# Last stage of a graph-and-experts kernel: the multiplication by c on VectorE in place of GpSimd, and two of sixteen tiles as plain float32

## The chip, the cores and the metric

The kernel runs on one core of one Trainium2 chip. The metric is device time in microseconds of one execution.

## The reference

Two layers, each a graph step over a dense 8192 x 8192 matrix `adj` and a mixture of 8 experts, on 8192 rows of 128 features, all float32. The last stage of the kernel computes the second graph product and the second mixture:

```python
x = x + adj_norm(adj) @ (layernorm(x) @ weight) + bias      # 8192 x 8192 by 8192 x 128
h = relu(einsum('td,edh->teh', layernorm(x), W1) + b1)      # 8 experts, 256 hidden
y = einsum('teh,ehd->ted', h, W2) + b2
x = x + einsum('td,ted->t', ...)                            # combine, top 2 of 8 gate weights
```

The gate weights (called c) are at least zero, so relu(z + b) * c is the same as relu((z + b) * c).

## The kernel before

A matrix product with float32 accuracy is done as three products in a reduced float32 form: both factors are split into a high part (a rounded copy) and a low part (the rest), and high by high, high by low and low by high are summed in PSUM. A product of two unsplit float32 tensors is one matmul in the program, and two records in the trace.

The last stage goes over 16 panels of 512 result rows. A panel has 16 steps (t), one for each 512 x 512 tile of `adj` (1 MB, 128 partitions x 2048). Three panels are in work at once, at the same step t: tiles of panel p (`gnn`), the chain of panel p-1 (scaling, layernorm, gate logits, top 2, weights c, their turn and their way over DRAM), and the experts of panel p-2 (`z` and `y`; a chunk s is one half of one expert's hidden units, 16 in all, one per step). The first two panels have no experts; after the 16th, two more passes have experts and no tiles. All queues are written out by hand, in the same order of steps on each engine:

- SyncE loads tile t into a ring of four buffers (`raw3`, L1274) once the tile four before it is split; stores c to DRAM (L1277) and loads it back, broadcast to all partitions, for one expert at a time (`load_c`, L1265, into `cb1`); SyncE runs some steps ahead of the other engines, so it stands at step 1 of the next pass, waiting for `ct`, when ScalarE copies `ct` out at step 13.
- ScalarE rounds tile t+1 to its high part in two halves (`split`, L1301), rounds the hidden layer of chunk t (`round_h`, L1313) and makes the hidden layer of chunk t+2 from PSUM with bias and relu (`relu`, L1307).
- GpSimd multiplies that hidden layer by c (L1359), nothing else.
- VectorE takes the low part of tile t+1 (two subtractions, L1370), the low part of the hidden layer of chunk t (`rest_h`, writes hL, L1375), and the small work of the chain in steps 2 to 6, 8, 10 and 11 (L1384 to L1454, L66 to L93).
- TensorE does the 12 matmuls of tile t (L1512 to L1514), then in steps 1, 7 and 12 turns (transposes) and in step 9 the logits, then z of chunk t+3 (3 matmuls, L1521 to L1523), then y of chunk t (3 matmuls, L1534 to L1536; at step 0 a bias matmul in front, L1532). z of a chunk needs the PSUM bank of the chunk two before; y needs hL.

The trace gives names of the program to the tensors: `raw`, `hi`, `lo`, `h`, `hH`, `hL`, `cb`, `ct`; every PSUM tensor is a `bank`. The first stage of the kernel (not touched) also has tiles done as plain float32, in L619.

Of the kernel before, what the change touches and what calls it, by code (L numbers as in the profile page):

```python
# [27 lines left out]
P = 128  # L28
N = 8192
# [7 lines left out]
EPS = 1e-5  # L37

RING3 = 4
SPARE3 = 2  # L40
RING1 = SPARE3 + 4

# [53 lines left out]
def program(nc, x, adj_tiles, w_gnn0, bias_gnn0, router_t, w1_0, b1_0, w2_0, b2_0,  # L96
# [14 lines left out]
    with ExitStack() as keep:  # L111
# [5 lines left out]
        def sem(name):  # L117
            return keep.enter_context(nc.semaphore(name))
# [104 lines left out]

        with ExitStack() as st:
            sb = maker(st)
            gH = sb("gH", [P, N], F32R)
            gL = sb("gL", [P, N], F32R)
# [24 lines left out]
            if3 = sb("if3", [P, BPP, E])  # L252
            m13 = sb("m13", [P, BPP, E])
            m23 = sb("m23", [P, BPP, E])
            ex3 = sb("ex3", [P, BPP])
            c3 = sb("c3", [P, BPP, E])
# [821 lines left out]
                turn_y(1, PANELS)  # L1078


        n2_ready = sem("n2_ready")
        xb_biased = sem("xb_biased")
        n2_turned = sem("n2_turned")
# [10 lines left out]
        with nc.Block() as block:  # L1094
# [11 lines left out]
            def _(act):  # L1106
                for p in range(PANELS + 1):
# [5 lines left out]
                    if p >= 1:  # L1113
                        q = p - 1
                        act.wait_ge(support_done, q + 1)
                        if q >= 4:
                            act.wait_ge(gL_done, q - 3)
                            act.wait_ge(xb_done, q - 3)
                        for b in range(BPP):
                            blk = q * BPP + b  # L1120
                            ins = nc.scalar.activation(gf[:, q % 4, b * P:(b + 1) * P],
                                                       bank[4 + q % 2][:, b * P:(b + 1) * P], ACT.Copy,
                                                       scale=dinv[:, blk:blk + 1])
                        ins.then_inc(g_scaled, 1)
                        act.wait_ge(g_scaled, q + 1)
                        nc.scalar.activation(gH[:, q * W:(q + 1) * W], gf[:, q % 4, :], ACT.Copy).then_inc(gH_done, 1)

            @block.gpsimd
            def _(pool):
                for p in range(PANELS + 2):  # L1130
# [5 lines left out]
                    if p >= 2:  # L1136
                        q = p - 2
                        pool.wait_ge(gH_done, q + 1)
                        nc.gpsimd.tensor_tensor(gL[:, q * W:(q + 1) * W], gf[:, q % 4, :],
                                                gH[:, q * W:(q + 1) * W].bitcast(F32), ALU.subtract  # L1140
                                                ).then_inc(gL_done, 1)

            @block.vector
# [51 lines left out]


        hi3_done = sem("hi3_done")
        lo3_done = sem("lo3_done")
        split3_used = sem("split3_used")
        o_copied = sem("o_copied")  # L1200
# [16 lines left out]
        relu_done = sem("relu_done")  # L1217
        scaled3 = sem("scaled3")
        hH3_done = sem("hH3_done")
        hL3_done = sem("hL3_done")  # L1220
# [35 lines left out]
        with nc.Block() as block:  # L1256
            @block.sync
            def _(sp):
# [10 lines left out]
                def panel(p, odd, tiles, chain, ffn, fin, ahead):  # L1269
                    for t in range(PANELS):  # L1270
                        if tiles and not (isinstance(p, int) and p == 0 and t < RING3 - 1):

                            sp.wait_ge(lo3_done, p * (2 * PANELS) + (2 * t + 2))
                            sp.dma_start(raw3[:, t % RING3, :], adj_tile(p, t)).then_inc(raw3_in[t % RING3], 16)  # L1274
                        if ffn and t == 1:
                            sp.wait_ge(ct3_ready, p - 1)
# [19 lines left out]
            def _(act):  # L1296
                def split(p, t):
                    for h in range(2):
                        act.wait_ge(raw3_in[t % RING3], (p * 4 + (t // RING3 + 1)) * 16)
                        act.wait_ge(split3_used, p * 32 + (2 * t + h + 1))  # L1300
                        nc.scalar.activation(hi3[:, (2 * t + h) % 4, :], raw3[:, t % RING3, h * HALF:(h + 1) * HALF],  # L1301
                                             ACT.Copy).then_inc(hi3_done, 1)

                def relu(c, s):
                    act.wait_ge(z3_done, c * S + (s + 1))
                    act.wait_ge(hL3_done, c * S + (s + 1))
                    nc.scalar.activation(h1[:, s % 4, :], ZB[s % 2][:], ACT.Relu, bias=b1s1[:, s // 2, s % 2:s % 2 + 1]  # L1307
                                         ).then_inc(relu_done, 1)

                def round_h(c, s):  # L1310
                    act.wait_ge(scaled3, c * S + (s + 9))
                    act.wait_ge(y3_done, c * S + (s + 1))
                    nc.scalar.activation(hH1[:, s % 2, :], h1[:, s % 4, :], ACT.Copy).then_inc(hH3_done, 1)  # L1313

                def panel(p, odd, tiles, chain, ffn, fin, ahead):
                    c = p - 1
                    for t in range(PANELS):
# [11 lines left out]
                            act.wait_ge(shifted3, p * 1)  # L1329
                            nc.scalar.activation(ex3[:], ex3[:], ACT.Exp).then_inc(exp3_done, 1)  # L1330
                        if ffn:
                            round_h(p - 2, t)
                        if ffn and t + 2 < S:
                            relu(p - 2, t + 2)
                        if chain and t + 2 >= S:
                            relu(c, t + 2 - S)
                        if chain and t == 0:
                            act.wait_ge(split3_used, p * 32 + 4)
# [6 lines left out]

                act.sem_inc(o_copied, 1)
                act.sem_inc(y3_copied, 1)
                act.sem_inc(relu_done, 4)
                split(0, 0)
                over_panels(act, panel)  # L1350

            @block.gpsimd
            def _(pool):
                pool.sem_inc(scaled3, 8)
                with pool.Fori(0, PANELS) as c:
                    for s in range(S):
                        pool.wait_ge(relu_done, c * S + (s + 5))
                        pool.wait_ge(cb3_in[(s // 2) % 4], (c * 2 + (s // 8 + 1)) * 16)
                        nc.gpsimd.tensor_tensor(h1[:, s % 4, :], h1[:, s % 4, :], cb1[:, (s // 2) % 4, :], ALU.mult  # L1359
                                                ).then_inc(scaled3, 1)  # L1360

            @block.vector
            def _(v):
                ch = Chain(v, dve3)

                def split(p, t):
                    for h in range(2):
                        v.wait_ge(hi3_done, p * 32 + (2 * t + h + 1))
                        slot = (2 * t + h) % 4
                        nc.vector.tensor_tensor(lo3[:, slot, :], raw3[:, t % RING3, h * HALF:(h + 1) * HALF],  # L1370
                                                hi3[:, slot, :].bitcast(F32), ALU.subtract).then_inc(lo3_done, 1)

                def rest_h(c, s):
                    v.wait_ge(hH3_done, c * S + (s + 1))
                    nc.vector.tensor_tensor(hL1[:, s % 2, :], h1[:, s % 4, :], hH1[:, s % 2, :].bitcast(F32),  # L1375
                                            ALU.subtract).then_inc(hL3_done, 1)

                def finish(p, f, odd):

# [76 lines left out]
                def panel(p, odd, tiles, chain, ffn, fin, ahead):  # L1456
# [3 lines left out]
                    for t in range(PANELS):  # L1460
# [28 lines left out]
                    if chain:  # L1489
                        assert ch.n == CHAIN3, ch.n  # L1490

                v.sem_inc(lo3_done, 8)
                v.sem_inc(hL3_done, 4)
                v.sem_inc(out_stored, 16)
# [4 lines left out]
            @block.tensor  # L1499
            def _(pe):  # L1500
                def gnn(p, t, odd):
                    for h in range(2):
                        unit = (2 * t + h) % 4
                        pe.wait_ge(lo3_done, p * 32 + (2 * t + h + 9))
                        if t == 0 and h == 0 and not (isinstance(p, int) and p < 2):
                            pe.wait_ge(o_copied, p * 1)
                        for b in range(2):
                            blk = slice((t * BPP + 2 * h + b) * P, (t * BPP + 2 * h + b + 1) * P)
# [112 lines left out]
```

## Time and profile before

| | before |
|---|---|
| median of 3 runs | 2809.89 us (2808.26 to 2812.26) |
| the profiled execution | 2813.18 us |
| its span, first to last instruction | 2811.4 us |
| mean granted TensorE clock | 0.964 of full speed |
| busy, share of the span: TensorE matmuls | 91% |
| VectorE | 87% |
| ScalarE | 50% |
| GpSimd | 54% |

Engines in the rows: PE is TensorE's matmuls, PEld its weight loads, DVE VectorE, ACT ScalarE, POOL GpSimd, SP SyncE (SPq its queue of transfers). Shares are means over stages with different limits; the last stage is the last 1245 us. Matmuls overlap in the pipeline, so their rate is read from their starts and not from their durations.

### The profile page before, as it was taken

What the parts mean: (1) busy time and instruction counts of PE and PEld (TensorE: products, weight loads), DVE (VectorE), ACT (ScalarE), POOL (GpSimd) and SP (SyncE); (2) the same over time, 40 slices, a digit from 0 to 9 for tenths busy, and PEclk for the clock granted to TensorE, in tenths of its full rate; (3) what the DMA queues carried; (4) which work ended last, traced back from release to release, by engine and by line L of the source; (5) the groups of instructions that cost most, each with busy time, mean ns of one, the idle gap of its engine ahead of it and who ended that gap; (6) DMA issues with size and microseconds to landing.
All of it is one profiled execution on the core that took longest, in us unless ns stands there. A gap on an engine that the chain in (4) does not pass through costs nothing. (4 is left out here: it accounts for less than half of the span.)

```text
span 2811.4 us, 38601 instructions
## 1 busy us (share of the span) xinstructions
PE 2545.4 (91%) x11485; PEld 1904.8 (68%) x11485; DVE 2455.2 (87%) x4300; ACT 1410.4 (50%) x1842; POOL 1523.1 (54%) x943
## 2 busy tenths in 40 slices
PE   3999999999999999659994799999999999999997
PEld 2666766767676777646663677777777777777775
DVE  7888888888888888968779899999999999999986
ACT  3222222223222232137774676676666667766765
POOL 1888688687868775438775113333333333333335
PEclk8999999999999999669997899999999999999998
DMA  6777677677767763125552787777677767777742
GB/s 231 263 264 266 245 266 264 247 266 255 265 249 265 256 248 106 35 66 150 138 148 80 282 333 246 263 252 255 247 261 251 254 251 253 256 258 257 260 173 60
DMA packets 203020, 631.52 MB, mean 225 GB/s; under 512 B 14737, under 2 KB 118241, under 8 KB 137313
## 3 DMA queue, kind: packets, MB, share of 16 engines
q1 hardware_dynamic: 198722, 627.96, 63.6%
q10 hardware_dynamic: 4128, 1.61, 0.3%
q8 instruction: 68, 1.11, 0.2%
q14 instruction: 102, 0.84, 0.1%
HBM read 620.56 MB, written 8.95 MB: 224 GB/s over the span
## 5 line engine op out<-in xcount | busy, mean ns | idle before, releaser
L1359 POOL TENSOR_TENSOR h<-h,cb 128x512 f32<-128x512 f32 x256 | 430.1, 1681 | 812.8 <-ACT h L1307 622.2
L516 POOL TENSOR_TENSOR accP<-accP,prod 128x512 f32<-128x512 f32 x450 | 765.7, 1702 | 133.7 <-DVE e_rows L540 84.3
L1370 DVE TENSOR_TENSOR lo<-raw,hi 128x1024 fp32r<-128x1024 f32 x512 | 654.5, 1311 | 55.6 <-ACT hi L1301 47.4
L1301 ACT ACTIVATE hi<-raw 128x1024 fp32r<-128x1024 f32 x512 | 536.7, 1059 | 263.1 <-PE bank L1514 245.1
L467 ACT ACTIVATE hi<-raw 128x1024 fp32r<-128x1024 f32 x272 | 287.7, 1061 | 723.6 <-PE bank L613 709.5
L548 DVE TENSOR_TENSOR lo<-raw,hi 128x1024 fp32r<-128x1024 f32 x272 | 510.2, 1915 | 0.0
L540 DVE CUSTOM_DVE_ANT_0 prod<-bank,raw 128x512 f32<-128x512 f32 x544 | 343.8, 687 | 157.6 <-POOL accP L516 89.7
L619 PE MATMUL bank<-raw,g 128*128 128x512 f32 x960 | 433.7, 594 | 0.0
L1512 PE MATMUL bank<-hi,gH 128*128 128x512 f32 x1024 | 401.7, 392 | 11.5 <-DVE lo L1370 11.4
L1514 PE MATMUL bank<-hi,gL 128*128 128x512 f32 x1024 | 399.8, 390 | 0.0
L1513 PE MATMUL bank<-lo,gH 128*128 128x512 f32 x1024 | 399.7, 390 | 0.0
L1375 DVE TENSOR_TENSOR hL<-h,hH 128x512 fp32r<-128x512 f32 x256 | 283.1, 1106 | 25.6 <-ACT hH L1313 24.5
L619 PEld LDWEIGHTS bank<-raw,g 128*128 128x128 f32 x960 | 174.1, 191 | 173.3 <-issue 173.3
L583 PE MATMUL bank<-ident,raw 128*128 128x128 f32 x2176 | 265.3, 276 | 28.7 <-DMA raw<-adj_tiles 28.7
L583 PEld LDWEIGHTS bank<-ident,raw 128*128 128x128 f32 x2176 | 250.4, 142 | 45.7 <-issue 28.9
L610 PE MATMUL bank<-hi,iwH 128*128 128x512 f32 x544 | 263.7, 485 | 18.6 <-POOL iwL L500 18.6
L982 POOL TENSOR_TENSOR h<-h,cb 128x512 f32<-128x512 f32 x128 | 191.4, 1511 | 87.9 <-DMA cb<-c_dram 42.9
L1512 PEld LDWEIGHTS bank<-hi,gH 128*128 128x128 f32 x1024 | 192.7, 188 | 54.9 <-DVE lo L1370 13.5
L1514 PEld LDWEIGHTS bank<-hi,gL 128*128 128x128 f32 x1024 | 192.7, 188 | 41.7
L1513 PEld LDWEIGHTS bank<-lo,gH 128*128 128x128 f32 x1024 | 192.8, 188 | 41.1
L613 PE MATMUL bank<-hi,iwL 128*128 128x512 f32 x544 | 214.8, 395 | 0.0
L612 PE MATMUL bank<-lo,iwH 128*128 128x512 f32 x544 | 212.9, 391 | 0.0
(210 smaller groups left out, 3784.0 us busy)
## 6 DMA issues: line engine op xcount, KB each, us to landing
raw<-adj_tiles SPq DMA_DIRECT2D x512, 1024.0 KB, 4.8
cb<-c_dram SPq DMA_DIRECT2D x256, 256.0 KB, 5.3
bt<-x SPq DMA_DIRECT2D x16, 256.0 KB, 2.8
xb_dram<-xn SPq DMA_DIRECT2D x16, 256.0 KB, 2.3
nb<-xb_dram SPq DMA_DIRECT2D x16, 256.0 KB, 5.2
out<-oT SPq DMA_DIRECT2D x16, 256.0 KB, 2.5
stage<-w ACTq DMA_DIRECT2D x2, 512.0 KB, 14.9
stage<-w SPq DMA_DIRECT2D x1, 1024.0 KB, 5.5
```

Of the source, the lines that this page charges most:

```text
L467: nc.scalar.activation(hi[:, unit % HS, :], slot(u.tile_b)[:, h * HALF:(h + 1) * HALF], ACT.Copy).then_inc(hi_done, 1)
L516: nc.gpsimd.tensor_tensor(acc, old, prod[:, u.n % 2, m * W:(m + 1) * W], ALU.add).then_inc(acc_step, 1)
L540: nc.vector.tensor_tensor_reduce(prod[:, u.n % 2, m * W:(m + 1) * W], PT[m][:], slot(t)[:, m * W:(m + 1) * W], 1.0, 0.0, ALU.mult, ALU.add ...
L548: nc.vector.tensor_tensor(lo[:, unit % HS, :], slot(u.tile_b)[:, h * HALF:(h + 1) * HALF], hi[:, unit % HS, :].bitcast(F32), ALU.subtract) ...
L583: last = nc.tensor.transpose(PT[m][:, b * P:(b + 1) * P], slot(u.tile_b)[:, b * W + m * P:b * W + (m + 1) * P], ident[:])
L619: last = nc.tensor.matmul(OI[u.ii][:], g0[:, u.j * BPP + b, :], slot(u.tile_a)[:, b * W:(b + 1) * W], start=False, stop=end)
L1301: nc.scalar.activation(hi3[:, (2 * t + h) % 4, :], raw3[:, t % RING3, h * HALF:(h + 1) * HALF], ACT.Copy).then_inc(hi3_done, 1)
L1359: nc.gpsimd.tensor_tensor(h1[:, s % 4, :], h1[:, s % 4, :], cb1[:, (s // 2) % 4, :], ALU.mult).then_inc(scaled3, 1)
L1370: nc.vector.tensor_tensor(lo3[:, slot, :], raw3[:, t % RING3, h * HALF:(h + 1) * HALF], hi3[:, slot, :].bitcast(F32), ALU.subtract).then_i ...
L1512: nc.tensor.matmul(OG[odd][:], gH[:, blk], hi3[:, unit, cols], start=first, stop=False)
L1513: nc.tensor.matmul(OG[odd][:], gH[:, blk], lo3[:, unit, cols], start=False, stop=False)
L1514: last = nc.tensor.matmul(OG[odd][:], gL[:, blk], hi3[:, unit, cols], start=False, stop=end)
```

## The change

VectorE adds the bias and multiplies by c in one instruction that reads PSUM (`scale`), in the place that relu had in the order of steps, but on VectorE, after `rest_h`. ScalarE's `relu` and GpSimd's block are gone. The relu moves into the rounding (`relu_h`) and, as a maximum with 0, into the subtraction of `rest_h`. Tiles 4 and 10 of each panel are not split: TensorE multiplies the raw tile by an unsplit copy of the other factor (`gF`), 4 float32 matmuls in place of 12, and the buffer is free for the next load when they are done. z now waits for `scale` and not for `relu`.

```diff
+PLAIN3 = (4, 10)
...
-                            sp.wait_ge(lo3_done, p * (2 * PANELS) + (2 * t + 2))
+                            old = (t - RING3) % PANELS
+                            lap = 0 if t >= RING3 else 1
+                            if old in PLAIN3:
+                                sp.wait_ge(plain3_used, p * len(PLAIN3) + (PLAIN3.index(old) + 1 - lap * len(PLAIN3)))
+                            else:
+                                sp.wait_ge(lo3_done, p * HALVES3 + (half3[old] + 2 + 8 - lap * HALVES3))
...
-                def relu(c, s):
-                    act.wait_ge(z3_done, c * S + (s + 1))
-                    act.wait_ge(hL3_done, c * S + (s + 1))
-                    nc.scalar.activation(h1[:, s % 4, :], ZB[s % 2][:], ACT.Relu, bias=b1s1[:, s // 2, s % 2:s % 2 + 1]
-                                         ).then_inc(relu_done, 1)
-
-                def round_h(c, s):
+                def relu_h(c, s):
                     act.wait_ge(scaled3, c * S + (s + 9))
                     act.wait_ge(y3_done, c * S + (s + 1))
-                    nc.scalar.activation(hH1[:, s % 2, :], h1[:, s % 4, :], ACT.Copy).then_inc(hH3_done, 1)
+                    nc.scalar.activation(hH1[:, s % 2, :], h1[:, s % 4, :], ACT.Relu).then_inc(hH3_done, 1)
...
-                        pool.wait_ge(relu_done, c * S + (s + 5))
-                        pool.wait_ge(cb3_in[(s // 2) % 4], (c * 2 + (s // 8 + 1)) * 16)
-                        nc.gpsimd.tensor_tensor(h1[:, s % 4, :], h1[:, s % 4, :], cb1[:, (s // 2) % 4, :], ALU.mult
-                                                ).then_inc(scaled3, 1)
...
+                def scale(c, s):
+
+                    v.wait_ge(z3_done, c * S + (s + 1))
+                    v.wait_ge(cb3_in[(s // 2) % 4], (c * 2 + (s // 8 + 1)) * 16)
+                    nc.vector.scalar_tensor_tensor(out=h1[:, s % 4, :], in0=ZB[s % 2][:],
+                                                   scalar=b1s1[:, s // 2, s % 2:s % 2 + 1],
+                                                   in1=cb1[:, (s // 2) % 4, :], op0=ALU.add, op1=ALU.mult
+                                                   ).then_inc(scaled3, 1)
+
                 def rest_h(c, s):
                     v.wait_ge(hH3_done, c * S + (s + 1))
-                    nc.vector.tensor_tensor(hL1[:, s % 2, :], h1[:, s % 4, :], hH1[:, s % 2, :].bitcast(F32),
-                                            ALU.subtract).then_inc(hL3_done, 1)
+                    nc.vector.scalar_tensor_tensor(out=hL1[:, s % 2, :], in0=h1[:, s % 4, :], scalar=0.0,
+                                                   in1=hH1[:, s % 2, :].bitcast(F32), op0=ALU.max, op1=ALU.subtract
+                                                   ).then_inc(hL3_done, 1)
...
                             rest_h(p - 2, t)
+                        if ffn and t + 2 < S:
+                            scale(p - 2, t + 2)
+                        if chain and t + 2 >= S:
+                            scale(c, t + 2 - S)
...
                 def gnn(p, t, odd):
+                    if t in PLAIN3:
+                        k = PLAIN3.index(t)
+                        pe.wait_ge(raw3_in[t % RING3], (p * 4 + (t // RING3 + 1)) * 16)
+                        for b in range(BPP):
+                            last = nc.tensor.matmul(OG[odd][:], gF[:, k, b * P:(b + 1) * P],
+                                                    raw3[:, t % RING3, b * W:(b + 1) * W], start=False, stop=False)
+                        last.then_inc(plain3_used, 1)
+                        return
...
-                    pe.wait_ge(relu_done, c * S + (s + 3))
+                    pe.wait_ge(scaled3, c * S + (s + 7))
```

The splits of ScalarE and VectorE skip the two tiles, their counters and the ring of halves go by 28 halves a panel in place of 32, and the stage before writes the unsplit blocks for these tiles into `gF`.

## Rows read from the trace of the kernel before

**Rows 1.** Three stretches of the last stage: length, busy us of engines, clock, DMA, GB/s.

```profile
1566.00:1664.00 98.00, 94.78 (x413) 76.88 (x414) 87.91 (x126) 73.72 (x75) 0.00 (x0) 0.97 0.94 352
1664.00:2736.00 1072.00, 1001.32 (x4396) 785.41 (x4395) 1009.56 (x1510) 742.30 (x965) 387.15 (x226) 1.00 0.70 252
2736.00:2811.00 75.00, 58.93 (x219) 41.53 (x217) 49.77 (x93) 41.23 (x67) 42.91 (x30) 0.89 0.19 57
```

**Rows 2.** Waits, 1900 to 2620 us: us in total, times, longest.

```profile
POOL h L1359 <- DMA cb<-c_dram: 53.1, 12, 5.2
...
PE bank L1534 <- DVE hL L1375: 46.7, 63, 1.3
```

**Rows 3.** The stores of c, 1900 to 2620 us: first and last start.

```profile
L1277 SPq DMA_DIRECT2D c_dram<-ct x9: 321/321/331, 1957.9 to 2570.1; - x9
```

**Rows 4.** Timeline of TensorE, first matmul of y: start, us, what, wait before.

```profile
2014.92 0.50 PE L1534 MATMUL bank<-hH,w2H 128*128 128x512 f32 x1 [0.63 <-DVE hL L1375]
...
2020.10 0.40 PE L1534 MATMUL bank<-hH,w2H 128*128 128x512 f32 x1
...
2024.21 0.39 PE L1534 MATMUL bank<-hH,w2H 128*128 128x512 f32 x1
...
2028.29 0.39 PE L1534 MATMUL bank<-hH,w2H 128*128 128x512 f32 x1
...
2047.08 0.50 PE L1534 MATMUL bank<-hH,w2H 128*128 128x512 f32 x1 [0.23 <-DVE hL L1375]
...
2052.43 0.50 PE L1534 MATMUL bank<-hH,w2H 128*128 128x512 f32 x1
...
2057.54 0.40 PE L1534 MATMUL bank<-hH,w2H 128*128 128x512 f32 x1
```

**Rows 5.** Timeline of VectorE in the same panel.

```profile
2034.17 2.35 DVE L1370 TENSOR_TENSOR lo<-raw,hi 128x1024 fp32r<-128x1024 f32 x2
2036.44 1.78 DVE L1375 TENSOR_TENSOR hL<-h,hH 128x512 fp32r<-128x512 f32 x1
...
2041.86 3.46 DVE L1370 TENSOR_TENSOR lo<-raw,hi 128x1024 fp32r<-128x1024 f32 x2 [0.77 <-ACT hi L1301]
```

**Rows 6.** Timeline of GpSimd over the same time.

```profile
2035.98 1.70 POOL L1359 TENSOR_TENSOR h<-h,cb 128x512 f32<-128x512 f32 x1 [4.65 <-ACT h L1307]
2042.80 3.68 POOL L1359 TENSOR_TENSOR h<-h,cb 128x512 f32<-128x512 f32 x2 [5.13 <-DMA cb<-c_dram]
```

**Rows 7.** Timeline of VectorE, step 2 of the next panel.

```profile
2058.41 0.69 DVE L1375 TENSOR_TENSOR hL<-h,hH 128x512 fp32r<-128x512 f32 x1
...
2059.91 1.13 DVE L1394 SCALAR_TENSOR_TENSOR x<-bank,dinv,nb 128x128 f32<-128x128 f32 x4 [0.21 <-DVE oT L1384]
2060.95 2.54 DVE L1370 TENSOR_TENSOR lo<-raw,hi 128x1024 fp32r<-128x1024 f32 x2
```

**Rows 8.** L1370 in the first two panels: shortest, median, longest ns.

```profile
L1370 DVE TENSOR_TENSOR lo<-raw,hi x64: 1208/1224/1226, 1566.8 to 1658.9; 128x1024 fp32r<-128x1024 f32 x64
```

**Rows 9.** Groups by line, 1900 to 2620 us: busy us, mean ns, idle before.

```profile
L1370 DVE TENSOR_TENSOR lo<-raw,hi 128x1024 fp32r<-128x1024 f32 x301 | 385.8, 1315 | 28.9 <-ACT hi L1301 26.2
...
L1375 DVE TENSOR_TENSOR hL<-h,hH 128x512 fp32r<-128x512 f32 x150 | 167.1, 1114 | 0.0
...
L1307 ACT ACTIVATE h<-bank,b1s 128x512 f32<-128x512 f32 x151 | 101.7, 674 | 0.2
...
L1384 DVE TENSOR_TENSOR oT<-bank,x 128x512 f32<-128x512 f32 x10 | 6.8, 683 | 0.0
```

**Rows 10.** Timeline of TensorE, a plain float32 tile of the first stage.

```profile
524.29 0.71 PE L583 MATMUL bank<-ident,raw 128*128 128x128 f32 x5
524.84 3.60 PE L619 MATMUL bank<-raw,g 128*128 128x512 f32 x8
```

**Rows 11.** Timeline of SyncE's queue, c stored and loaded back.

```profile
2034.37 0.32 SPq L1277 DMA_DIRECT2D c_dram<-ct  x1
...
2038.88 0.33 SPq L1265 DMA_DIRECT2D cb<-c_dram  x1
```

More of the change, by code:

```diff
@@ L225, in program @@
             sb = maker(st)
-            gH = sb("gH", [P, N], F32R)
-            gL = sb("gL", [P, N], F32R)
+            gH = sb("gH", [P, N - len(PLAIN3) * W], F32R)
+            gL = sb("gL", [P, N - len(PLAIN3) * W], F32R)
+            gF = sb("gF", [P, 2 * len(PLAIN3), W])
             hi3 = sb("hi3", [P, 4, HALF], F32R)
@@ L1078, in _ @@
                 turn_y(1, PANELS)
+        HALF3 = W // 2
+        HALVES3 = 2 * (PANELS - len(PLAIN3))
+        half3 = [2 * sum(u not in PLAIN3 for u in range(t)) for t in range(PANELS)]
         n2_ready = sem("n2_ready")
@@ L1125, in _ @@
                         act.wait_ge(g_scaled, q + 1)
-                        nc.scalar.activation(gH[:, q * W:(q + 1) * W], gf[:, q % 4, :], ACT.Copy).then_inc(gH_done, 1)
+                        dst = gF[:, PLAIN3.index(q), :] if q in PLAIN3 else gH[:, half3[q] * HALF3:(half3[q] + 2) * HALF3]
+                        nc.scalar.activation(dst, gf[:, q % 4, :], ACT.Copy).then_inc(gH_done, 1)
             @block.gpsimd
@@ L1138, in _ @@
                         pool.wait_ge(gH_done, q + 1)
-                        nc.gpsimd.tensor_tensor(gL[:, q * W:(q + 1) * W], gf[:, q % 4, :],
-                                                gH[:, q * W:(q + 1) * W].bitcast(F32), ALU.subtract
+                        if q in PLAIN3:
+                            pool.wait_ge(gL_done, q)
+                            pool.sem_inc(gL_done, 1)
+                            continue
+                        cols = slice(half3[q] * HALF3, (half3[q] + 2) * HALF3)
+                        nc.gpsimd.tensor_tensor(gL[:, cols], gf[:, q % 4, :], gH[:, cols].bitcast(F32), ALU.subtract
                                                 ).then_inc(gL_done, 1)
@@ L1197, in program @@
         hi3_done = sem("hi3_done")
+        plain3_used = sem("plain3_used")
         lo3_done = sem("lo3_done")
@@ L1216, in program @@
         z3_done = sem("z3_done")
-        relu_done = sem("relu_done")
         scaled3 = sem("scaled3")
@@ L1298, in split @@
                     for h in range(2):
+                        if t in PLAIN3:
+                            continue
                         act.wait_ge(raw3_in[t % RING3], (p * 4 + (t // RING3 + 1)) * 16)
-                        act.wait_ge(split3_used, p * 32 + (2 * t + h + 1))
-                        nc.scalar.activation(hi3[:, (2 * t + h) % 4, :], raw3[:, t % RING3, h * HALF:(h + 1) * HALF],
+                        act.wait_ge(split3_used, p * HALVES3 + (half3[t] + h + 1))
+                        nc.scalar.activation(hi3[:, (half3[t] + h) % 4, :], raw3[:, t % RING3, h * HALF:(h + 1) * HALF],
                                              ACT.Copy).then_inc(hi3_done, 1)
-                def relu(c, s):
-                    act.wait_ge(z3_done, c * S + (s + 1))
-                    act.wait_ge(hL3_done, c * S + (s + 1))
-                    nc.scalar.activation(h1[:, s % 4, :], ZB[s % 2][:], ACT.Relu, bias=b1s1[:, s // 2, s % 2:s % 2 + 1]
-                                         ).then_inc(relu_done, 1)
-                def round_h(c, s):
+                def relu_h(c, s):
                     act.wait_ge(scaled3, c * S + (s + 9))
                     act.wait_ge(y3_done, c * S + (s + 1))
-                    nc.scalar.activation(hH1[:, s % 2, :], h1[:, s % 4, :], ACT.Copy).then_inc(hH3_done, 1)
+                    nc.scalar.activation(hH1[:, s % 2, :], h1[:, s % 4, :], ACT.Relu).then_inc(hH3_done, 1)
                 def panel(p, odd, tiles, chain, ffn, fin, ahead):
@@ L1331, in panel @@
                         if ffn:
[L1332 to L1336, printed above, removed]
+                            relu_h(p - 2, t)
                         if chain and t == 0:
-                            act.wait_ge(split3_used, p * 32 + 4)
+                            act.wait_ge(split3_used, p * HALVES3 + 4)
                             if fin:
@@ L1347, in _ @@
                 act.sem_inc(y3_copied, 1)
-                act.sem_inc(relu_done, 4)
                 split(0, 0)
                 over_panels(act, panel)
[L1352 to L1356, printed above, removed]
-                        pool.wait_ge(relu_done, c * S + (s + 5))
-                        pool.wait_ge(cb3_in[(s // 2) % 4], (c * 2 + (s // 8 + 1)) * 16)
-                        nc.gpsimd.tensor_tensor(h1[:, s % 4, :], h1[:, s % 4, :], cb1[:, (s // 2) % 4, :], ALU.mult
-                                                ).then_inc(scaled3, 1)
             @block.vector
@@ L1367, in split @@
                     for h in range(2):
-                        v.wait_ge(hi3_done, p * 32 + (2 * t + h + 1))
-                        slot = (2 * t + h) % 4
+                        if t in PLAIN3:
+                            continue
+                        v.wait_ge(hi3_done, p * HALVES3 + (half3[t] + h + 1))
+                        slot = (half3[t] + h) % 4
                         nc.vector.tensor_tensor(lo3[:, slot, :], raw3[:, t % RING3, h * HALF:(h + 1) * HALF],
                                                 hi3[:, slot, :].bitcast(F32), ALU.subtract).then_inc(lo3_done, 1)
+                def scale(c, s):
[5 more added lines that the diff above has]
+                                                   ).then_inc(scaled3, 1)
                 def rest_h(c, s):
                     v.wait_ge(hH3_done, c * S + (s + 1))
-                    nc.vector.tensor_tensor(hL1[:, s % 2, :], h1[:, s % 4, :], hH1[:, s % 2, :].bitcast(F32),
-                                            ALU.subtract).then_inc(hL3_done, 1)
+                    nc.vector.scalar_tensor_tensor(out=hL1[:, s % 2, :], in0=h1[:, s % 4, :], scalar=0.0,
+                                                   in1=hH1[:, s % 2, :].bitcast(F32), op0=ALU.max, op1=ALU.subtract
+                                                   ).then_inc(hL3_done, 1)
                 def finish(p, f, odd):
@@ L1490, in panel @@
                         assert ch.n == CHAIN3, ch.n
+                v.sem_inc(scaled3, 8)
                 v.sem_inc(lo3_done, 8)
@@ L1501, in gnn @@
                 def gnn(p, t, odd):
+                    if t in PLAIN3:
+                        k = PLAIN3.index(t)
[5 more added lines that the diff above has]
+                        return
                     for h in range(2):
-                        unit = (2 * t + h) % 4
-                        pe.wait_ge(lo3_done, p * 32 + (2 * t + h + 9))
+                        unit = (half3[t] + h) % 4
+                        pe.wait_ge(lo3_done, p * HALVES3 + (half3[t] + h + 9))
                         if t == 0 and h == 0 and not (isinstance(p, int) and p < 2):
@@ L1507, in gnn @@
                         for b in range(2):
-                            blk = slice((t * BPP + 2 * h + b) * P, (t * BPP + 2 * h + b + 1) * P)
+                            blk = slice((half3[t] * 2 + 2 * h + b) * P, (half3[t] * 2 + 2 * h + b + 1) * P)
                             cols = slice(b * W, (b + 1) * W)
```

## The prediction

> **What bounds the kernel now.** I read the stretches first [rows 1]. The last stage is three of them: two panels of tiles without expert work (98 us), fourteen full panels (1072 us), two panels with expert work and no tiles (75 us). The fourteen are where the change acts. In them TensorE is busy 93% and VectorE 94% of the time, at a granted clock of 1.00 (2.4 GHz), GpSimd 36%, DMA 70%. One full panel takes (2570.1 − 1957.9) / 8 = 76.5 us, from the nine stores of c [rows 3]. Two engines at 94% leave open which of them is the bound, so the waits come next [rows 2]: in these 720 us TensorE's matmuls wait for one thing, hL from VectorE. VectorE is late, TensorE idles, and nothing that TensorE does is late for VectorE by more than it can absorb.
>
> How much TensorE idles is better read from the starts of the first matmul of y, one per step [rows 4]. An undisturbed step is 2028.29 − 2024.21 = 4.08 us for 18 matmuls, 0.227 each. Steps with extra work: step 0 (bias matmul) 5.35, step 1 (two turns of four blocks) 5.11, step 9 (logits) 5.18; steps 7 and 12 have one turn each, which I take as half of step 1's 1.03. TensorE's own need per panel is 16 × 4.08 + 1.27 + 1.03 + 1.10 + 2 × 0.5 = 69.7 us. So 76.5 − 69.7 = 6.8 us of each panel is waiting. That is the most the change can win there, before what it adds.
>
> Why VectorE is late: the same instruction has two durations. The two subtractions of a tile take 2.35 us at 2034.17, but 3.46 at 2041.86; hL takes 0.69 at 2058.41, but 1.78 at 2036.44, just after a GpSimd multiplication began at 2035.98 and while it ran [rows 5 to 7]. Each time 1.1 us more. In the two panels in which GpSimd does nothing [rows 1], all 64 subtractions took 1.208 to 1.226 us [rows 8], where in the full panels the mean is 1.315; hL has a mean of 1.114 [rows 9]. Per panel these two lines lose 32 × 0.10 + 16 × 0.43 = 10.1 us, and the rest of the 16 meetings fall on the small instructions of the chain; 16 × 1.1 = 17.6 us is the bound for all.
>
> The Trainium skill (SBUF — State Buffer, "Who interferes with whom") says that a vector instruction with two SBUF inputs contends with a GpSimd instruction that reads SBUF and that the loser blocks fully; the trace agrees with its 1.1 us.
>
> **The change, part by part.**
>
> *GpSimd's 16 multiplications per panel go.* VectorE gets back up to 17.6 us per panel.
>
> *ScalarE's relu from PSUM goes* (0.674 us × 16, [rows 9]). ScalarE is busy 69% [rows 1], so this is worth nothing by itself. The relu inside the rounding keeps the rounding's instruction and length.
>
> *VectorE gets 16 scalar_tensor_tensor from PSUM, 128x512.* The trace of this stage has no such row. Nearest: tensor_tensor with one PSUM input, same size, 0.683 [rows 9]; scalar_tensor_tensor from PSUM at 128x128, four in 1.13 [rows 7], that is 0.28 each, and with 384 more elements at the rate of the subtractions (1.21 us for 1024, so at most 0.45 us) 0.73. I take the same-size row, 0.68, of which about 0.08 overlaps the next (a pair of 1.21 takes 2.35 to its end and 2.27 to hL's start, 2034.17 to 2036.44), so 0.60; bounds 0.60 and 0.75: 9.6 to 12 us per panel. The rest hL becomes the same kind of instruction from SBUF; between 0 and 0.07 us more, 0 to 1.1 per panel.
>
> *Two tiles of sixteen are not split.* VectorE loses 4 subtractions (4.5 us), ScalarE 4 roundings, hidden. TensorE does 4 float32 matmuls instead of 12: a float32 tile of the same shape in the first stage ran from 525.00 (end of the turns) to 528.44, 3.44 us in eight records [rows 10], against 12 × 0.227 = 2.72: +0.7 us per tile, +1.4 per panel, all on TensorE's path. By the Trainium skill (FP8 and Floating Point Precision, "TensorE Precision Notes") true FP32 takes four passes where the reduced kind takes one; 16 passes for 12 would be 3.63 us, the row's 3.44 is used.
>
> VectorE per panel: busy 1009.6 / 14 = 72.1 [rows 1]; − 17.6 − 4.5 + 9.6 = 59.6, with the dear ends 63. TensorE: 69.7 + 1.4 = 71.1. TensorE becomes the bound by 8 us or more, if no single step makes it wait.
>
> *Step by step.* From the earliest start of lo (2041.86, released by the rounding) to an undelayed y (2047.08 less its 0.23 wait) are 5.0 us [rows 4, 5]; VectorE needs 2.3 + 0.7 in it, so it may be 1.8 us or more late. A plain step costs VectorE 2.27 + 0.60 + 0.60 = 3.5 of 4.08. The dearest chain step is step 2: 2060.95 − 2058.41 − 0.60 = 1.9 us more [rows 7], 5.4 in all: 1.3 late, inside the allowance. Step 3 then skips a split (tile 4) and steps 9 to 10 have the other one, so the debt is repaid. I allow 0.9 us per panel for steps that are near the edge.
>
> *The wait that moves.* scale for a new chunk stands in VectorE's queue at step 14 and waits for c: ct, store, broadcast load. Before, GpSimd waited alone [rows 2]: the store was issued at 2034.37, the load at 2038.88 (behind the store's landing) [rows 11], and GpSimd started on it at 2042.80 [rows 6], 8.4 us after the store's issue. ct's copy takes about as long as z's three matmuls, so with TensorE as the bound the store goes out about when y of step 12 starts. VectorE comes to it 4.08 + 2.2 = 6.3 us after that y. It stands some 2.2 us, with the next split, hL of step 15 and all after it queued behind. Allowance 1.8: 0 to 0.5 us is lost, inside the 0.9. Each microsecond of later landing costs one more.
>
> *Later release of raw.* SyncE's wait for tiles 8 and 14 is now for TensorE, about a step later, with the loads of cb behind in its queue. The ring is four tiles, four steps or 16 us deep; the landing of cb, behind a tile in the same queue, takes 3.9 [rows 6, 11], so the release is hidden in full panels; in the first two, with DMA at 94%, TensorE's 2 × 1.4 = 2.8 us are added, with up to 10 if the queue runs dry.
>
> **Sum.** Full panels: 71.1 + 0.9 = 72.0, saved 4.5 × 14 = 63 us. First two: +3. Last two (75 us): GpSimd's 30 multiplications take 1.43 us each [rows 1] and stand between relu and rounding, TensorE's six matmuls of a step 1.36, and 30 meetings of 1.1 us go; how much of these 33 us is on the path I can't read, since the wait for c is there too. I take − 5 (0 to − 12). Together − 65. The profiled execution took 2813.2 us, 1.8 around its span of 2811.4, and is 3.3 above the median 2809.9. 2813.2 − 65 = 2748; against the median 2745.
>
> **Rivals.**
>
> *A. Half cover.* VectorE stays late in chain steps (dear ends of the costs, ScalarE's rounding behind n3H or ct in steps 8 and 13, c late by 2 us). For it: in steps 8 and 13 the subtraction starts late now already. Then 2 to 3.5 us of the 6.8 wait stay: a panel of 73.1 to 74.6, 27 to 48 us saved, with the ends time 2760 to 2781. Chance 0.2.
>
> *B. VectorE becomes the bound, slower.* One mechanism: the 1.1 us are not GpSimd's doing, and stay. Then VectorE has 72.1 − 4.5 + 9.6 = 77.2 busy, at its 94% a panel of 82: + 5.5 × 14 = +77, with the ends 2885. It decides from a VectorE need above 76.5. The Trainium skill (Perfetto Trace Analysis, "Optimizing Scalar/DVE Operations") advises to move work off a saturated DVE, here the change moves work onto it; that rule alone would give this rival, though the same section warns of the shared port. Against B: the 64 subtractions without GpSimd had no long one [rows 8]. Chance 0.04.
>
> *C. c's landing sets the panel.* Needs c later by what is left of the allowance and the 5.4 us that the panel gains, some 15 us from the store in place of 8.4; GpSimd's 12 waits average 4.4 us [rows 2], so landings scatter little. Time 2810 or more. Chance 0.03.
>
> *D. All covered and the tail gains fully:* 76.5 − 71.1 = 5.4 × 14 = 76, first panels + 3, tail − 5 to − 12: 2725 to 2732. Chance 0.23. The forecast itself (2732 to 2760) has 0.5.
>
> **Numbers.** 2745, range 2724 to 2780: it holds the forecast, D and nearly all of A; B and C are left out. A difference of 0.2% (5.6 us) is about what a measurement of this kernel tells from none. Faster 0.92 (forecast, A, D less a little), within 0.2%: 0.02, slower 0.06.
>
> **What would show it.** After: VectorE's subtraction never above 1.23 us and hL near 0.69; scale near 0.68; TensorE's wait for hL nearly gone; a panel of about 72 us; a wait of 2 us of VectorE for cb once per panel; the float32 tile 3.44 us. Wrong if long subtractions remain, if scale is above 0.9, or if the wait for cb exceeds 4 us.

## The result and the profile after

The changed kernel takes 2767.6 us in the median (2766.7 to 2769.6, 4 runs) against 2809.2 (2808.3 to 2812.3, 4 runs): ratio 0.9851, 95% interval 0.9834 to 0.9868. It is faster by 42 us, 1.5%; the forecast was 65 faster. The range 2724 to 2780 holds the time, but the time lies above the forecast's own band (2732 to 2760), where rival A, with a chance of 0.2, put it (2760 to 2781). The profiled execution has a span of 2765.4 us, 46.0 less than before.

The stretches of the changed kernel, with the columns of [rows 1]; the middle one is again the fourteen full panels:

```profile
1565.00:1668.00 103.00, 98.94 (x402) 75.70 (x403) 77.67 (x119) 62.64 (x65) 0.00 (x0) 0.96 0.87 344
1668.00:2691.50 1023.50, 995.39 (x4251) 764.03 (x4251) 868.02 (x1674) 559.89 (x679) 0.00 (x0) 1.00 0.72 262
2691.50:2765.00 73.50, 59.20 (x246) 42.70 (x244) 54.49 (x128) 23.32 (x39) 0.00 (x0) 0.96 0.20 58
```

VectorE is busy 868.0 / 14 = 62.0 us a panel where it was 72.1, TensorE now 97% of the time. The stores of c (as [rows 3]) give the panel. The bias matmul of step 0, two records in each of 16 passes (fourteen full ones, then the two without tiles), marks where a pass begins. The first fence is of the changed kernel, the second of the kernel before; in each, the line with x32 has the first and the last of these records, and the timeline line is the one that starts the first pass without tiles:

```profile
L1292 SPq DMA_DIRECT2D c_dram<-ct x9: 315/321/321, 1948.8 to 2538.1; - x9
...
L1553 PE MATMUL bank<-ct,b2s x32: 587/640/692, 1671.6 to 2736.2; 8*128 8x512 f32 x32
...
2698.14 1.12 PE L1553 MATMUL bank<-ct,b2s 8*128 8x512 f32 x2
```

```profile
L1532 PE MATMUL bank<-ct,b2s x32: 587/640/692, 1667.7 to 2778.8; 8*128 8x512 f32 x32
...
2736.51 1.12 PE L1532 MATMUL bank<-ct,b2s 8*128 8x512 f32 x2
```

A panel takes (2538.1 − 1948.8) / 8 = 73.66 us instead of 76.53. Up to the first mark it is + 3.9. The fourteen full passes, from the first mark to the start of the first pass without tiles, take 1026.5 us instead of 1068.8 (− 42.3). From there to the last mark it is 38.1 instead of 42.3 (− 4.2), and behind that 29.2 instead of 32.6 (− 3.4), so the two passes without tiles give 7.6. Together − 46.0.

The groups by line of the changed kernel, 1900 to 2600 us (as [rows 9]), show the durations that the prediction used:

```profile
L1368 DVE TENSOR_TENSOR lo<-raw,hi 128x1024 fp32r<-128x1024 f32 x266 | 314.8, 1219 | 21.2 <-ACT hi L1318 14.6 <-issue 3.8
...
L1375 DVE SCALAR_TENSOR_TENSOR h<-bank,b1s,cb 128x512 f32<-128x512 f32 x153 | 114.2, 747 | 72.7 <-DMA cb<-c_dram 56.2 <-PE bank L1544 16.4
L1382 DVE SCALAR_TENSOR_TENSOR hL<-h,hH 128x512 fp32r<-128x512 f32 x153 | 104.7, 684 | 0.0
...
L1519 PE MATMUL bank<-raw,gF 128*128 128x512 f32 x157 | 70.6, 592 | 0.0
...
L1424 DVE TENSOR_SCALAR nb<-x,mv,r 128x128 f32<-128x128 f32 x40 | 11.1, 342 | 0.0
```

The long instructions are gone: the subtraction has a mean of 1.219 us instead of 1.315, hL 0.684 instead of 1.114. But scale, the new line (L1375), has 72.7 us of idle time in front of it in these 9.5 panels, 7.6 us a panel, and so it is the first place to look. The waits of the changed kernel over the same time:

```profile
DVE h L1375 <- DMA cb<-c_dram: 56.2, 24, 3.2
PEld bank L1555 <- DVE hL L1382: 30.1, 29, 2.3
...
PE bank L1555 <- DVE hL L1382: 18.8, 20, 1.9
DVE h L1375 <- PE bank L1544: 16.4, 14, 2.3
```

Twenty-four waits for c in 9.5 panels are more than the one per panel that was foreseen. These are VectorE, SyncE and TensorE of the changed kernel around one that was not foreseen (timelines; the last line of the first fence is hL of step 7, which stands behind the wait in VectorE's queue):

```profile
2064.86 0.69 DVE L1382 SCALAR_TENSOR_TENSOR hL<-h,hH 128x512 fp32r<-128x512 f32 x1
2067.80 0.75 DVE L1375 SCALAR_TENSOR_TENSOR h<-bank,b1s,cb 128x512 f32<-128x512 f32 x1 [2.25 <-DMA cb<-c_dram]
...
2071.76 0.69 DVE L1382 SCALAR_TENSOR_TENSOR hL<-h,hH 128x512 fp32r<-128x512 f32 x1
```

```profile
2058.45 0.93 SPq L1289 DMA_DIRECT2D raw<-adj_tiles  x2
2059.64 0.33 SPq L1275 DMA_DIRECT2D cb<-c_dram  x1
```

```profile
2054.66 3.59 PE L1519 MATMUL bank<-raw,gF 128*128 128x512 f32 x8
...
2066.95 0.39 PE L1555 MATMUL bank<-hH,w2H 128*128 128x512 f32 x1
...
2072.51 0.50 PE L1555 MATMUL bank<-hH,w2H 128*128 128x512 f32 x1 [0.86 <-DVE hL L1382]
```

Read from the third fence up: TensorE uses the plain tile until 2058.25. Only then SyncE issues tile 8 into its place; tile 9, whose buffer was free before, goes right behind, and only after it the load of c for expert 4, at 2059.64. It lands 8.1 us later, with two tiles (2 MB) issued 1.2 us ahead of it, where [rows 6, 11] had 3.9 behind one tile. VectorE stands for it 2.25 us in step 6, the chain's norm and hL of step 7 come late, and TensorE's step 7 takes 2072.51 − 2066.95 = 5.56 us, about 1.0 more than the 4.54 of the same step in a run without that wait (e4_const). The same happens at the other plain tile, in step 12, with waits of 2.0 to 2.5 us. In five of these panels the profile puts that wait down to a matmul of z, but there it was c too: in the panel shown, z of the chunk had ended a step before (its L1544 starts at 2017.20), while the load of c for expert 7, issued at 2014.17, landed 7.9 us later, at 2022.1, and scale started at 2022.17. These five are part of the fourteen waits for L1544 above; the other nine, of 0.55 us in step 10, are for z itself. With step 14, that makes three waits for c a panel, 29 in 9.5 panels.

### The profile page after: what moved, and what is told of

Read it like the earlier page. It is cut to its first block and busy times, and to the rows that moved or that the text cites. A ratio compares the mean times of both kernels' runs of the same rounds, so it can differ in the third digit from the quotient of the medians.

```text
span 2765.4 us, 37236 instructions
## 1 busy us (share of the span) xinstructions
PE 2542.7 (92%) x11357; PEld 1882.9 (68%) x11357; DVE 2307.5 (83%) x4492; ACT 1200.7 (43%) x1522; POOL 1090.5 (39%) x685
## 5 line engine op out<-in xcount | busy, mean ns | idle before, releaser
L1318 ACT ACTIVATE hi<-raw 128x1024 fp32r<-128x1024 f32 x448 | 469.0, 1058 | 350.5 <-PE bank L1535 322.6
L469 ACT ACTIVATE hi<-raw 128x1024 fp32r<-128x1024 f32 x272 | 287.7, 1061 | 723.4 <-PE bank L615 709.4
L1368 DVE TENSOR_TENSOR lo<-raw,hi 128x1024 fp32r<-128x1024 f32 x448 | 530.4, 1219 | 55.4 <-ACT hi L1318 45.7
L550 DVE TENSOR_TENSOR lo<-raw,hi 128x1024 fp32r<-128x1024 f32 x272 | 511.4, 1919 | 0.0
L1533 PE MATMUL bank<-hi,gH 128*128 128x512 f32 x896 | 353.1, 394 | 10.0 <-DVE lo L1368 9.9
L1535 PE MATMUL bank<-hi,gL 128*128 128x512 f32 x896 | 350.3, 391 | 0.0
L1534 PE MATMUL bank<-lo,gH 128*128 128x512 f32 x896 | 350.0, 391 | 0.0
L1375 DVE SCALAR_TENSOR_TENSOR h<-bank,b1s,cb 128x512 f32<-128x512 f32 x256 | 191.1, 746 | 121.9 <-DMA cb<-c_dram 92.9
L984 POOL TENSOR_TENSOR h<-h,cb 128x512 f32<-128x512 f32 x128 | 191.5, 1511 | 87.5 <-DMA cb<-c_dram 42.5
L1533 PEld LDWEIGHTS bank<-hi,gH 128*128 128x128 f32 x896 | 169.1, 189 | 47.3 <-DVE lo L1368 11.3
L1010 DVE TENSOR_TENSOR hL<-h,hH 128x512 fp32r<-128x512 f32 x128 | 155.6, 1224 | 51.8 <-ACT hH L943 49.6
L1535 PEld LDWEIGHTS bank<-hi,gL 128*128 128x128 f32 x896 | 168.9, 189 | 36.2
```

Of the source, the lines that this page charges most:

```text
L469: nc.scalar.activation(hi[:, unit % HS, :], slot(u.tile_b)[:, h * HALF:(h + 1) * HALF], ACT.Copy).then_inc(hi_done, 1)
L550: nc.vector.tensor_tensor(lo[:, unit % HS, :], slot(u.tile_b)[:, h * HALF:(h + 1) * HALF], hi[:, unit % HS, :].bitcast(F32), ALU.subtract) ...
L1318: nc.scalar.activation(hi3[:, (half3[t] + h) % 4, :], raw3[:, t % RING3, h * HALF:(h + 1) * HALF], ACT.Copy).then_inc(hi3_done, 1)
L1533: nc.tensor.matmul(OG[odd][:], gH[:, blk], hi3[:, unit, cols], start=first, stop=False)
L1534: nc.tensor.matmul(OG[odd][:], gH[:, blk], lo3[:, unit, cols], start=False, stop=False)
L1535: last = nc.tensor.matmul(OG[odd][:], gL[:, blk], hi3[:, unit, cols], start=False, stop=end)
```

## The experiments

All ratios are against the kernel before on the same chip (2809.2 us for e1 to e4, 2808.4 for e5 to e8); "panel" is the distance of the stores of c. Where the text gives the time of a single step, it is the distance of the first matmuls of y, read over 1890 to 2640 us.

**e1_early: the loads of c ahead of the late tiles.** SyncE's order within a panel:

```diff
                     for t in range(PANELS):
+                        if ffn and t == 4:
+                            load_c(p - 2, 2)
+                        if ffn and t % 2 and 5 <= t <= 13:
+                            load_c(p - 2, (t + 1) // 2)
                         if tiles and not (isinstance(p, int) and p == 0 and t < RING3 - 1):
...
-                        if ffn and t == 2:
-                            load_c(p - 2, 0)
-                        if ffn and t % 2 and t >= 3:
-                            load_c(p - 2, (t - 1) // 2)
+                        if ffn and t in (2, 3):
+                            load_c(p - 2, t - 2)
```

> After the change with one thing moved: SyncE issues the loads of c for experts 2 to 7 one or two steps earlier and ahead of that step's tile, so the loads for experts 4 and 7 no longer stand behind the late tiles 8 and 14. Theory L (late release of the plain tiles' buffers bunches tile transfers ahead of c, and VectorE waits for c in steps 6 and 12): the waits of VectorE for cb in these steps go, the one in step 14 stays, cb waits fall from 6.1 us a panel to about 2.2, the 1 us that TensorE loses in step 7 comes back, time 2768 - 14 x 1 = 2754 (2748 to 2760). Rival Q (VectorE's queue is simply too full in the chain steps, the waits for cb fill time that it would be late anyway): no gain, 2768 within 3.

2740.9 us (2736.8 to 2746.7), ratio 0.9750 (0.9734 to 0.9767). The waits of this run, 1900 to 2600 us:

```profile
DVE h L1377 <- DMA cb<-c_dram: 13.7, 9, 1.7
PE bank L1557 <- DVE hL L1384: 2.5, 8, 0.7
```

One wait for c a panel is left, of 1.5 us; TensorE's waits for hL fell from 18.8 to 2.5 us. A panel is 71.69 us. Rival Q is out. The gain, 27 us or 1.97 a panel, is twice the 14 that I expected, and the time lies below the expected 2748 to 2760: I had counted only step 7. TensorE's step 15 also fell, from 4.96 to 6.10 us (median 5.33) to 4.24 to 4.59 (median 4.42); without any wait for c it is 4.08 (e4_const).

**e4_const: no wait for c at all.**

```diff
-                    v.wait_ge(cb3_in[(s // 2) % 4], (c * 2 + (s // 8 + 1)) * 16)
...
-                                                   in1=cb1[:, (s // 2) % 4, :], op0=ALU.add, op1=ALU.mult
+                                                   in1=gF[:, 0, :], op0=ALU.add, op1=ALU.mult
```

(with two waits elsewhere, on SyncE for the load before in the same buffer and on ScalarE for the store before, that keep the order of the loads). The run leaves the product with c out, so it is a probe and no version to use.

> After the change, but VectorE multiplies by a fixed tile in SBUF and not by c, so it waits for no load of c; the loads are still made. Leaves out: the product with c. Theory L: no wait of VectorE for c at all, TensorE loses nothing, a panel falls from 73.7 to 71.3 us, time 2768 - 33 = 2735 (2730 to 2742). Rival Q: the wait for c fills VectorE's slack only, TensorE still waits for hL, above 2755.

2723.5 us (2721.8 to 2725.3), ratio 0.9693 (0.9677 to 0.9710). The stores of c in this run:

```profile
L1294 SPq DMA_DIRECT2D c_dram<-ct x10: 308/320/321, 1934.9 to 2575.4; - x10
```

A panel is (2575.4 − 1934.9) / 9 = 71.17 us; the prediction's floor for TensorE was 71.1. In its list of waits no matmul waits for hL any more. So all that the full panels of the changed kernel lose against that floor, 2.5 us each, 35 us in all, hangs on the waits for c. The run is 44 us faster than the changed kernel, and faster than the expected 2730 to 2742: the full panels gained as expected, and the other 9 lie where there are no full panels.

**e2_noplain: no plain tile, GpSimd's work on VectorE.** `PLAIN3 = ()`.

> After the change with no plain tiles: all sixteen tiles are split, everything else as in the change. Theory L: TensorE gets back 1.46 us a panel for the float32 tiles and 1 us for step 7, VectorE's 4.5 us more still leave it below TensorE: 2768 - 14 x 2.4 - 4 = 2730 (2725 to 2745). Rival Q: without the skipped splits VectorE is late in steps 3 to 7 and 11 to 12, TensorE waits for hL there, 2768 or more.

2741.4 us (2736.1 to 2742.6), ratio 0.9753 (0.9736 to 0.9769), a panel 71.71 us. The time is in the range of theory L, but both theories hold in part: the buffers are free in time (one wait for c a panel, 1.5 us), TensorE needs 1.5 us less, but it waits more often for hL: 69 times for the weights and 27 times for the matmul in 9.8 panels.

```profile
DVE h L1374 <- DMA cb<-c_dram: 15.3, 10, 1.7
PE bank L1554 <- DVE hL L1381: 10.9, 27, 0.7
```

**e3_plainonly: the plain tiles alone,** with `relu` on ScalarE, GpSimd's block and the subtraction of `rest_h` as before.

> Before with the two plain tiles alone: GpSimd multiplies, ScalarE does the relu from PSUM. Both theories: the 16 meetings of VectorE and GpSimd stay. VectorE gets 4.5 us a panel back, TensorE needs 1.46 more: 2809 - 14 x (4.5 - 1.5) = 2767 if all of it is on the path, 2809 - 14 x 1 = 2795 if the debt of the chain steps stays where it is; I expect 2780. If the plain tiles are what the change lives on, it is at or below 2768.

2777.8 us (2774.7 to 2780.7), ratio 0.9890 (0.9874 to 0.9907), as expected. A panel is 74.15 us. GpSimd's wait for c in this run, against [rows 2]:

```profile
POOL h L1377 <- DMA cb<-c_dram: 184.9, 33, 7.9
```

33 waits of 5.6 us instead of 12 of 4.4: the late loads are there with GpSimd too. What they cost is not separated. In the one panel read, GpSimd's first multiplication behind such a wait starts at 2138.45, and ScalarE's rounding of that chunk only at 2144.03, behind other work of its own, so y did not wait for c there. TensorE still loses 1.1 us in step 8 and 1.2 in step 13 of this run (5.18 and 5.38 against 4.11 and 4.17 in e4_const).

**e5_early0: c of expert 0 ahead of tile 2 as well.**

```diff
+                        if ffn and t in (2, 3, 4):
+                            load_c(p - 2, t - 2)
+                        if ffn and t % 2 and 5 <= t <= 13:
+                            load_c(p - 2, (t + 1) // 2)
                         if tiles and not (isinstance(p, int) and p == 0 and t < RING3 - 1):
```

> e1_early with one step more: c of experts 0, 1 and 2 is also loaded ahead of that step's tile (tiles 2, 3 and 4 come behind). Theory L (what is left of TensorE's loss at the reload of c is the landing of c for expert 0 behind a 1 MB tile): VectorE's wait in step 14, 1.5 us a panel in e1_early, shrinks or goes, the panel falls from 71.69 to the 71.2 of the run with a fixed tile, 2741 - 5 = 2736 (2731 to 2739). Rival: the way c, store, landing, load sets it, not the tile, 2741.

2733.8 us (2731.2 to 2736.9), ratio 0.9732 (0.9718 to 0.9745). VectorE's waits for c are 4.9 us in 7 times over 1900 to 2600 us, from 13.7 in 9; a panel is 71.36 us. The intervals of e1_early and this run overlap; the direction and the waits agree with theory L.

**e8_noplain0: that order of loads with no plain tile.**

> e5_early0 with no plain tile. Theory C: TensorE needs 69.7 but waits for hL in steps 5 and 6 (1.5 us a panel), some 0.3 less in step 15 than e2_noplain: 2741 - 4 = 2737 (2732 to 2742). Rival: the early loads help the chain steps too, 2725.

2743.4 us (2735.9 to 2748.9), ratio 0.9759 (0.9742 to 0.9776), above the expected 2732 to 2742 and not told apart from e2_noplain. A panel is 72.48 us (e2_noplain: 71.71). The starts of the first matmul of y (as [rows 4]) in steps 3 to 6 show what the plain tile is for. First an ordinary panel, then one of the dearest, with the line of VectorE that goes before it:

```profile
2045.76 0.39 PE L1554 MATMUL bank<-hH,w2H 128*128 128x512 f32 x1
2049.84 0.40 PE L1554 MATMUL bank<-hH,w2H 128*128 128x512 f32 x1
2054.39 0.50 PE L1554 MATMUL bank<-hH,w2H 128*128 128x512 f32 x1 [0.27 <-DVE hL L1381]
2059.42 0.50 PE L1554 MATMUL bank<-hH,w2H 128*128 128x512 f32 x1 [0.66 <-DVE hL L1381]
```

```profile
2101.33 2.36 DVE L1367 TENSOR_TENSOR lo<-raw,hi 128x1024 fp32r<-128x1024 f32 x2 [2.16 <-issue]
```

```profile
2117.96 0.50 PE L1554 MATMUL bank<-hH,w2H 128*128 128x512 f32 x1
2123.05 0.50 PE L1554 MATMUL bank<-hH,w2H 128*128 128x512 f32 x1 [0.72 <-DVE hL L1381]
2127.69 0.50 PE L1554 MATMUL bank<-hH,w2H 128*128 128x512 f32 x1 [0.25 <-DVE hL L1381]
2132.72 0.50 PE L1554 MATMUL bank<-hH,w2H 128*128 128x512 f32 x1 [0.65 <-DVE hL L1381]
```

In the ordinary panel steps 4, 5 and 6 take 4.08, 4.55 and 5.03 us where an undisturbed one takes 4.08; with 0.13 in step 7 it loses 1.55 us, about what the two plain tiles cost together (1.46) and twice what tile 4 alone costs (0.73). In the other one step 4 takes 5.09 as well. There VectorE had stood 2.16 us in step 0 with no releaser in the trace. Of ten panels from 1886 us on, three have such stands of 2.1 to 2.3 us; just these have the dear step 4, and they last 73.0, 73.3 and 74.7 us from mark to mark. A fourth lasts 74.5 through its steps 0 and 1 (6.4 and 6.7 us), the other six 71.2 to 71.9. So part of this run's time comes from disturbances whose cause is open; its ordinary panels are no slower than those of e2_noplain. With tile 4 plain, in e7_one below, steps 5 and 6 take 4.08 each and step 4 the 4.81 of a plain tile, behind such stands too.

**e7_one: that order of loads with one plain tile, 4.** `PLAIN3 = (4,)`; a panel then has 30 halves, so the slots of `hi3` and `lo3` follow the panel's parity:

```diff
-                        slot = (half3[t] + h) % 4
+                        slot = (half3[t] + h + 2 * odd) % 4
```

> e5_early0 with one plain tile (4) in place of two. Theory C (a plain tile costs TensorE 0.73 us and pays only by relieving VectorE in the chain steps 2 to 6, where TensorE waits 1.5 us a panel without it; the tile at 10 relieves nothing that anyone waits for): TensorE needs 70.4, time 2736 - 14 x 0.7 = 2726 (2720 to 2732). Rival: tile 10 is needed too, for steps 10 to 12: no better than e5_early0.

2728.6 us (2726.3 to 2730.7), ratio 0.9710 (0.9697 to 0.9724), the fastest complete version here, 39 us below the changed kernel. Against no plain tile (e8_noplain0) the intervals are apart, so tile 4 pays, in part, it seems, by giving VectorE room after the stands. Against two (e5_early0) they overlap, and the panel fell by only 0.13 us (71.23) where theory C had 0.7: VectorE's waits for c are back to 14.4 us in 10 times. So tile 10 does relieve something, nearly as much as it costs. It shows at the end of the panel: step 15 takes 4.48 us in the median (4.08 to 4.82) with one plain tile and 4.08 with two (e5_early0). Which instruction between tile 10 and step 15 makes the difference, I did not separate.

**e6_poolback: GpSimd at work again.**

```diff
+            @block.gpsimd
+            def _(pool):
+                pool.sem_inc(z_pool, 1)
+                with pool.Fori(0, PANELS) as c:
+                    for s in range(S):
+                        pool.wait_ge(scaled3, c * S + (s + 9))
+                        pool.wait_ge(z_pool, c * S + (s + 1))
+                        nc.gpsimd.tensor_tensor(gF[:, 2, :], gF[:, 0, :], gF[:, 1, :], ALU.mult).then_inc(z_pool, 1)
```

> After the change, with GpSimd at work again beside it: in the last stage it multiplies two fixed SBUF tiles into a third (128x512), once per step, released by scale, and nothing waits for it. Theory G (a GpSimd multiplication holds a two-input instruction of VectorE for 1.1 us): VectorE's busy time of a full panel goes from 62.0 to about 79.6, it is the bound, a panel of 80 us or more, 2768 + 14 x 7 = 2866 (2830 to 2890). Rival S (the long instructions of before came from VectorE's own order, not from GpSimd): 2768 within 5.

2838.7 us (2836.9 to 2839.1), ratio 1.0102 (1.0087 to 1.0118): 71 us slower than the changed kernel through work that nobody waits for, and slower than before. The subtractions of the changed kernel and of this run, 1900 to 2500 us (shortest, median, longest), and this run's groups:

```profile
L1368 DVE TENSOR_TENSOR lo<-raw,hi x227: 1204/1219/1227, 1899.0 to 2496.4; 128x1024 fp32r<-128x1024 f32 x114
```

```profile
L1378 DVE TENSOR_TENSOR lo<-raw,hi x215: 1203/1220/2355, 1898.2 to 2495.3; 128x1024 fp32r<-128x1024 f32 x108
...
L1378 DVE TENSOR_TENSOR lo<-raw,hi 128x1024 fp32r<-128x1024 f32 x215 | 314.7, 1503 | 2.2 <-issue 1.0 <-ACT hi L1319 0.6
...
L1434 DVE TENSOR_SCALAR nb<-x,mv,r 128x128 f32<-128x128 f32 x32 | 16.7, 583 | 0.0
```

The median is the same, the longest is 1.13 us longer: the two durations of [rows 5] are back. VectorE is busy 96% (984.8 of 1022 us), 75.2 us a panel. That is 13.2 more than in the changed kernel and not 17.6, which was an upper bound: 28 × 0.28 = 8.0 us fall on the subtractions, the rest on small instructions such as nb (0.342 to 0.583 us); hL was not met (mean 0.682). So the panel is 78.0 us and not 80, and the time is 2839 and not 2866.

## Why the prediction was right, and which step failed

- *VectorE was late because of GpSimd:* shown, by taking the work away (no subtraction above 1.227 us) and by putting unrelated work back (e6_poolback). Rival B is refuted: 16 × 0.747 = 12 us a panel were moved onto the busier engine, and in e2_noplain, where nothing else was taken from it, it is busy 946.3 of 1022 us, 66.4 a panel, against 72.1 before. The Trainium skill (SBUF — State Buffer, "Who interferes with whom") says that a vector instruction with two SBUF inputs contends with a GpSimd instruction that reads SBUF; the subtractions of e6_poolback agree (1.13 us longer). The Trainium skill (Perfetto Trace Analysis, "Optimizing Scalar/DVE Operations") says that moving work off a saturated VectorE may make sense, even to GpSimd, and warns that these two share an SBUF read port; here the warning held, and moving work the other way gave 68 us (e2_noplain).
- *VectorE's need:* forecast 59.6 to 63 us a panel, measured 62.0. scale lasts 0.747 and not 0.68; the scaled 128x128 row (0.73) was the better neighbour than the tensor_tensor of the same size. The next instruction starts 0.67 after it. The rest hL costs nothing extra (0.684).
- *TensorE's need:* 71.1 forecast; with all waits for c away the panel is 71.17. The float32 tile took 3.59 us in eight records as in [rows 10], and a step with it 4.81 us, 0.73 above 4.08.
- *The wait of step 14:* foreseen at 2.2 us, measured 2.09 at 2031.61, at most 3.2; its price after the other waits were gone was 0.5 us a panel (71.69 against 71.17), inside the 0.9 allowed.
- *The step that failed* is "The ring is four tiles, four steps or 16 us deep; [...] so the release is hidden in full panels". For the tiles themselves it is true: in the full panels no split is in the list of waits with a tile's transfer as its releaser. It is false for what stands behind it in SyncE's queue. I worked out the depth of the ring, and not when the loads of c behind the late wait are due: they go out 1.4 us after TensorE's use ends, behind two tiles, and land in 8 us. That is 1.97 us a panel or 27 us (e1_early): 71.17 + 0.5 + 1.97 = 73.64 is the panel that was measured (73.66), where the forecast had 71.1 + 0.9 = 72.0.
- *Sum:* the full passes gave 42.3 where 63 was forecast, the first panels cost 3.9 (forecast 3), the two last passes gave 7.6 (forecast 5, from 0 to 12). No run shows the + 3.9 to be the plain tiles' doing: the same mark lies between 1664.0 and 1673.7 us over the runs, at 1664.0 with plain tiles (e3_plainonly) and at 1669.1 and 1671.5 without (e2_noplain, e8_noplain0), against 1667.7 before. That this term came out near its forecast was luck. And the range held the time because it was drawn to take in nearly all of rival A, not because its central sum was right: that was 23 us off.
- *Rival A* had the right size and, of its three mechanisms, only the last in part: c late, but through the tiles ahead of it and at two more places, not dear instructions or the rounding.
- *The parts do not add.* Plain tiles alone gave 31 us, scale on VectorE alone 68, both 42. Both relieve VectorE, and it has no use for more relief than brings it below TensorE; the price of the plain tiles on TensorE and their late buffers are paid in any case.

## What to carry to other kernels

When a buffer comes free later, list what stands behind its wait in the same queue, with the time each is due, before calling the later release hidden: the transfer that pays is often not the one that waits. When an engine has two durations for one instruction, look for a neighbour's instruction at the same time before pricing a move. A wait can be charged to the wrong releaser: compare when the named work ended with when the other transfer landed. Two edits that relieve the same engine are worth together no more than its distance to the next bound.

## What the runs showed of the hardware

A GpSimd multiplication of 128x512 float32 in SBUF, on tiles that nothing else writes, makes a two-input subtraction on VectorE that it meets 1.13 us longer (1.22 to 2.355), and leaves scale, with one input in PSUM, at 0.744 us (0.735 to 0.753). nb, a tensor_scalar of 128x128 with one tensor input in SBUF, goes from 0.342 to 0.583 us in the mean, so not only instructions with two tensor inputs pay. A load of c of 256 KB landed in 3.9 us behind one tile and in 8.1 behind two that were issued within 1.2 us of it; over all loads of c from 1900 us on, the median is 4.9 us before (3.3 to 6.6, to 2620 us) and 6.9 after (3.9 to 8.9, to 2600 us). In e5_early0 VectorE's subtraction also stood four times, 11.6 us in all over 1900 to 2600 us, where the trace names no releaser:

```profile
DVE lo L1368 <- issue: 11.6, 4, 3.4
```

One such stand of 2.37 us in e7_one was in step 0 and made TensorE wait 0.46 us for hL. In e5_early0, e7_one and e8_noplain0 the stands above 2 us come in step 0 of every second panel, 142 to 145 us apart, which is one turn of the loop in the program, whose body is two panels (e8_noplain0 has one more, in step 1). Their cause stays open.
